# One positional product in four of an attention stage, on VectorE instead of GpSimd

## The edit

In every unit whose number is 3, 7 or 11 in a sequence the product goes to VectorE. These products count on a semaphore of their own. The value product waits for the products of its last two units, one on each semaphore, and the exponential waits on whichever semaphore counts the unit whose place in the ring it takes.

```diff
-        probs = Steps(sem("b_probs"), unit_names)
+        vector_units = [v for v in range(NU) if v % KV == KV - 1]
+        probs = Steps(sem("b_probs"), [n for v, n in enumerate(unit_names) if v not in vector_units])
+        v_probs = Steps(sem("b_vector_probs"), [unit_names[v] for v in vector_units])
...
+        def wait_probs(eng, n, v):
+
+            wait(eng, v_probs if v in vector_units else probs, n, unit_names[v])
...
                     for v, (t, g, kt) in enumerate(UNITS):
-                        wait(pool, exps, n, f"unit{v}")
-
-                        wait(pool, pvs, n if v >= RING_P else n - 1, f"pv{len(PV) - 1 - v // KV}")
-                        nc.gpsimd.tensor_tensor(pr[:, v % RING_P, :], ex[:, v % RING_E, :],
-                                                bias[:, g, t - kt, :, :].rearrange("p r n -> p (r n)"), ALU.mult)\
-                            .then_inc(probs.sem, 1)
+                        if v not in vector_units:
+                            wait(pool, exps, n, f"unit{v}")
+
+                            wait(pool, pvs, n if v >= RING_P else n - 1, f"pv{len(PV) - 1 - v // KV}")
+                            nc.gpsimd.tensor_tensor(pr[:, v % RING_P, :], ex[:, v % RING_E, :],
+                                                    bias[:, g, t - kt, :, :].rearrange("p r n -> p (r n)"), ALU.mult)\
+                                .then_inc(probs.sem, 1)
...
-                wait(pe, probs, n, f"unit{KV * p + KV - 1}")
+                for v in (KV * p + KV - 2, KV * p + KV - 1):
+                    wait_probs(pe, n, v)
...
-                            wait(act, probs, n if v >= RING_E else n - 1, f"unit{(v - RING_E) % NU}")
+                            wait_probs(act, n if v >= RING_E else n - 1, (v - RING_E) % NU)
...
+            def weigh(n, v):
+                t, g, kt = UNITS[v]
+                wait(dve, exps, n, f"unit{v}")
+                wait(dve, pvs, n if v >= RING_P else n - 1, f"pv{len(PV) - 1 - v // KV}")
+                nc.vector.tensor_tensor(pr[:, v % RING_P, :], ex[:, v % RING_E, :],
+                                        bias[:, g, t - kt, :, :].rearrange("p r n -> p (r n)"), ALU.mult)\
+                    .then_inc(v_probs.sem, 1)
...
                         if v in DIV1_AT:
                             divide(n, 1, DIV1_AT[v])
+                        if v in vector_units:
+                            weigh(n, v)
                         for step in A_AT.get(v, []):
                             phase_a(step, n + 2 if step == "x" else n + 1, 1 - par)
```

More of the change, by code:

```diff
@@ L1898, in _ @@
         def _(dve):
-            for s in (a_vec, *div, c_vec, norm_vec):
+            for s in (a_vec, *div, c_vec, norm_vec, v_probs):
                 s.start(dve)
```

## The program it belongs to

```
q = (x @ Wq.T).reshape(B, S, G, rep, D)      # 4 key heads of 4 query heads each, D = 16
k = (x @ Wk.T).reshape(B, S, G, D)
v = (x @ Wv.T).reshape(B, S, G, D)
bias = alibi_bias(S, H, x.dtype).reshape(G, rep, S, S)   # -slope * sqrt(i - j), -inf above the diagonal
scores = jnp.einsum('bqgrd,bkgd->bgrqk', q, k) * scale + bias
attn = jax.nn.softmax(scores, axis=-1)
o = jnp.einsum('bgrqk,bkgd->bqgrd', attn, v).reshape(B, S, Hd)
return o @ Wo.T
```

## Baseline

| what | value |
|---|---|
| time, median of 3 (lowest to highest) | 1893.31 us (1891.77 to 1894.35) |
| the profiled execution's own time / span | 1897.74 us / 1895.9 us |
| TensorE matmul busy | 1486.0 us (78%) |
| VectorE busy | 1124.9 us (59%) |
| ScalarE busy | 805.1 us (42%) |
| GpSimd busy | 727.8 us (38%) |
| positional products on GpSimd | 192, 245.4 us, 1295 ns each |
| mean granted TensorE clock | 0.905 |

### One profiled run, no edit

How to read it: one execution, slowest core, us unless ns; L and a number is a source line. 1 busy time by engine, 2 the same in 40 slices (tenths; PEclk the granted TensorE clock), 3 DMA queues, 4 the chain that set the end, 5 groups by cost and what they waited for, 6 DMA issues and landing times. The chain is left out here.

```text
span 1895.9 us, 37968 instructions
## 1 busy us (share of the span) xinstructions
PE 1486.0 (78%) x10883; PEld 977.8 (52%) x10885; DVE 1124.9 (59%) x2397; ACT 805.1 (42%) x1611; POOL 727.8 (38%) x740
## 2 busy tenths in 40 slices
PE   3575754299996899978887604998989897899998
PEld 1232324177775666646665502555556554456565
DVE  3889893765553444446655445676666666355554
ACT  3656553144443444434555002444444444244343
POOL 2454641055553011133221672776766676000000
PEclk9788875599998999989999857999989999899999
DMA  6234340022222344444444430000000000000000
GB/s 219 93 108 155 108 158 2 3 73 77 77 77 78 114 122 123 122 126 137 136 133 127 155 89 6 2 2 1 1 2 1 2 1 1 1 12 23 11 22 23
DMA packets 92754, 129.07 MB, mean 68 GB/s; under 512 B 12416, under 2 KB 72704, under 8 KB 92288
## 3 DMA queue, kind: packets, MB, share of 16 engines
q1 hardware_dynamic: 80384, 94.37, 15.6%
q0 software_dynamic: 12288, 33.57, 5.7%
HBM read 63.67 MB, written 64.23 MB: 67 GB/s over the span
## 5 line engine op out<-in xcount | busy, mean ns | idle before, releaser
L1707 POOL TENSOR_TENSOR moe_lo<-moe_lo,moe_hi 128x512 f32<-128x512 f32 x192 | 245.4, 1295 | 150.9 <-ACT moe_lo L1884 148.9
L1884 ACT ACTIVATE moe_lo<-ps 128x512 f32<-128x512 f32 x192 | 114.4, 596 | 157.2 <-PE ps L1818 154.9
L1931 DVE TENSOR_REDUCE at_top<-ps 128x2 f32<-128x512 f32 (+1 forms) x204 | 130.6, 681 | 68.5 <-PE ps L1772 66.3
L945 POOL DMA_INDIRECT slots<-sh_split,sh_slot x128 | 124.4, 972 | 103.6 <-DMA slots<-sh_split,sh_slot 58.7
L111 PE MATMUL ps<-tm_xhi,l_hi 128*128 128x512 f16 x192 | 79.4, 413 | 65.3 <-POOL tm_xlo L293 65.3
L1813 PE MATMUL ps<-at_q,moe_hi 128*128 128x512 f16 x384 | 115.9, 384 | 8.7 <-issue 7.9
L111 PE MATMUL ps<-ff_xhi,l_hi 128*128 128x512 f16 x256 | 97.8, 382 | 2.4 <-DVE ff_xlo L2175 2.4
L112 PE MATMUL ps<-ff_xhi,l_lo 128*128 128x512 f16 x256 | 97.8, 382 | 0.0
L113 PE MATMUL ps<-ff_xlo,l_hi 128*128 128x512 f16 x256 | 97.8, 382 | 0.0
L2081 POOL COPY ff_xc<-x 128x1024 f32 x9 | 10.3, 1141 | 219.0 <-PE ps L2094 209.9
L2210 DVE TENSOR_TENSOR moe_lo<-moe_hi,ps 128x512 f32<-128x512 f32 x64 | 43.7, 683 | 79.8 <-ACT moe_hi L2154 79.8
(11 more groups left out here) (326 smaller groups left out, 4749.6 us busy)
## 6 DMA issues: line engine op xcount, KB each, us to landing
slots<-x SPq DMA_DIRECT2D x80, 256.0 KB, 3.0
tm_wraw<-in_moe SPq DMA_DIRECT2D x64, 186.0 KB, 2.4
even_xs<-slots SPq DMA_DIRECT2D x85, 128.0 KB, 2.1
odd_xs<-slots SPq DMA_DIRECT2D x85, 128.0 KB, 2.2
results<-even_y SPq DMA_DIRECT2D x80, 128.0 KB, 1.7
results<-odd_y SPq DMA_DIRECT2D x80, 128.0 KB, 1.7
x<-in_x SPq DMA_DIRECT2D x4, 1024.0 KB, 11.0
out<-x SPq DMA_DIRECT2D x8, 512.0 KB, 2.9
```

What stands on the lines that cost most here:

```text
L945: nc.gpsimd.indirect_dma_start(k.d_slots[c], bass.IndirectOffsetOnAxis(slot[:, u, j:j + 1], 0), split[:, u, :], None).then_inc(scattered[c ...
L1707: nc.gpsimd.tensor_tensor(pr[:, v % RING_P, :], ex[:, v % RING_E, :], bias[:, g, t - kt, :, :].rearrange("p r n -> p (r n)"), ALU.mult)\
L1884: nc.scalar.activation(ex[:, v % RING_E, :], ps[:, 3 + v % 2, :], ACT.Exp, scale=SCALE)\
L1931: nc.vector.tensor_reduce(top[:, t, g, r0:r0 + heads], ps[:, 1 + u % 2, :].rearrange("p (r n) -> p r n", r=heads), AX_X, ALU.max).then_inc ...
```

## Expected

TensorE, busy nearly all the time in attention, was taken as the bound. Delays of 0.3 + 0.7 + 1.0 us, less 0.6 (three of four sequences) and 0.4, left about 1.1; times 16, 18 us: 1911 us, range 1884 to 1929.

## Timing with the edit

New time over old: 1.0121, so slower.

The kernel became slower: 1915.23 us (median of 4 runs, 1912.6 to 1918.14) against 1892.54 us, ratio 1.0121 with a 95% interval of 1.0102 to 1.0139. The medians lie 22.7 us apart.

The account below looks back on a forecast made before the run.

Parts of the forecast that it names:

- Unit 3: Its product on VectorE stands in front of four successive reductions; TensorE's next maxima wait for banks: 0.7 us later per sequence.
- Unit 7: Its product on VectorE, after its exponential, stands between second and third of four reductions: the third starts 1.0 us later.
- Unit 11: At a sequence's end, its product behind the divide ends at 1387.34, GpSimd's at 1387.03: value product 0.3 us later.
- The deduction of 0.6 us: Taken off the delay where no variance is computed in front of the divide, three of four sequences.
- The deduction of 0.4 us: Some 0.4 us taken off each sequence's delay for VectorE operations that run less beside GpSimd.
- The price of a product: One moved product on VectorE was taken as 681 ns, from the nearest row, an addition of the same size.
- The strongest way to the other side: Reduction delays vanish in TensorE's queue, unit 11's product ends the GpSimd wait: about 1877 us; faster by over 0.2%: 0.19.

## Looking back

### Why the prediction was right

The time was forecast at 1911 us (1884 to 1929), slower; 1915.23 us was measured. The main cause is the one it named: two of the three products, those of units 3 and 7 of a sequence's 12, stand on VectorE in front of reductions for which TensorE's next row maxima wait. TensorE's wait for the reductions rose from 1.3 to 27.6 us, while the wait ahead of the value product, which the move of unit 11 was to shorten, fell only from 20.6 to 12.3 us. The order of VectorE's instructions alone shows it: with the products of units 3 and 7 moved behind the two reductions of their slot, all three still on VectorE, the ratio to the kernel before fell from 1.0121 to 1.0045; with only unit 3 on VectorE the same step took it from 1.0067 to 1.0005, which is the kernel before within the error.

The forecast added up delays of each sequence: 0.7 us for unit 3, 1.0 for unit 7, 0.3 for unit 11, less 0.6 where no variance is computed and less 0.4. Each term against the kernel that does this part alone:

- Unit 3 holds up four reductions, charged with 0.7 us a sequence: right in kind, too small. With unit 3 alone on VectorE the sequence grew by 0.94 us (the kernel by 0.67%).
- Unit 7, standing between the second and third of four reductions and waiting for its exponential first, charged with 1.0 us: right in kind, a little small. With unit 7 alone the sequence grew by at least 1.15 us and the kernel by 1.05%; there TensorE also waited 5 us more at the turns of the loop, which is not explained.
- Unit 11, said to end 0.3 us later than GpSimd's product because it stands behind the divide: charged to every sequence, this is wrong. It was read from the one sequence in four that computes variances ahead of the divide. In the other three the divide ends earlier. The deduction of 0.6 us for them turned the charge into a gain of 0.3 us there; with unit 11 alone on VectorE they were 0.50 us shorter and the kernel took 0.9972 of the time before. In the change this gain is outweighed by the loss of the other two.
- The deduction of 0.4 us for less running beside GpSimd: not borne out. The moved products themselves ran beside GpSimd's, and took 0.92 and 1.01 us there, not 0.69; the multiplication of the divide took 0.63 us in the mean, where it had taken 0.61.
- The price of a product, 681 ns by an addition of the same size: right where GpSimd was idle, 0.69 us; the mean over 48 was 843 ns.

So the sum was 1.1 us a sequence where 22.7 us over 16 are 1.4. That it came so close is in part luck: the delays of units 3 and 7 taken too small and the 0.4 us taken off without effect made it too low, the gain of unit 11 taken too small made it too high, and the three moves together cost some 0.3 us a sequence less than one by one, which no term foresaw.

The strongest way to the other side was that the delays of the reductions would vanish in TensorE's queue and the change gain 16 us. The delays did not vanish. The gain at the end exists, but unit 11 alone was worth about 5 us, not 16: its product on VectorE still ended 0.55 us after GpSimd's product of unit 10.

The "GPSIMD Engine Reference" of the Trainium skill, section "Engine selection", sends elementwise work on a tile to VectorE, with GpSimd about half as fast on two inputs. The trace agrees on the instruction, 1.27 us against 0.69. The kernel still lost 1.2%, so the instruction's price was not what counted: VectorE's reductions behind it start later as well, and TensorE waited for them.

### What to carry to other kernels

Before an instruction moves to a less busy engine, ask what stands behind it in that engine's order and who waits for that; the engine's share of busy time (59% here) does not answer it. One product placed behind the two reductions that TensorE needed cost nothing that could be told from zero (ratio 1.0005, 0.9993 to 1.0018), and placed in front of them it cost 0.67%. Try the parts of such a change one by one: here one of the three moves was a gain of 0.28%, hidden under two losses. And read a step that decides the sign in more than one iteration of the loop, if the iterations differ.

### What the runs showed of the hardware

In these traces VectorE and GpSimd hold each other up when both work on two inputs in on-chip memory, and the one that starts second pays. In the kernel after, unit 3's product on VectorE started at 1234.62 and took 0.92 us, while GpSimd was at work:

```profile
1232.31 2.67 POOL L1714 TENSOR_TENSOR moe_lo<-moe_lo,moe_hi 128x512 f32<-128x512 f32 x2 [3.63 <-ACT moe_lo L1892]
```

GpSimd ended at 1234.98 and VectorE at 1235.54, 0.56 us later; unit 11's product ended 0.55 us after GpSimd's. With GpSimd idle the same product took 0.69 us in all. The divide's multiplication took 0.42 us when it started 0.24 us ahead of GpSimd's product (unit 11 alone on VectorE) and 1.19 us when it started 0.36 us behind it (units 3 and 7 behind the reductions). In the other direction, GpSimd's product took 1.58 us instead of 1.27 when VectorE's had started 0.23 us earlier.

"SBUF — State Buffer" of the Trainium skill, section "Who interferes with whom", says that a VectorE instruction with two inputs in this memory contends with a GpSimd instruction that reads it, and that the order of issue decides who is held up. The trace agrees with both, by the 0.42 and 1.19 us of one and the same multiplication. So a shift of 0.7 us on VectorE can turn into 1.5. In the kernel with the products behind the reductions the divide's multiplication takes 0.77 us longer than in the kernel before in 12 of 16 sequences, and 0.52 us less in the other four (0.66 instead of 1.18 us), 7.2 us in all, where 8.5 us of the loss remain. That it is the cause of them is argued and not shown, as TensorE also waits 4.2 us there for the maxima ahead of their transposition. How much of the change's own 22.7 us is such contention was not isolated either. Unit 3's product took 0.92 us in front of the reductions and 0.67 behind them, so that up to 0.25 us of its 0.94 can be contention.
